# Stages ahead of the experts interleaved by chunk, with one reciprocal for each group of chunks

### What is the reference?

```python
# tokenizer: 64 images of 49 patches, 768 inputs each, 128 features
x = patches @ W_patch + b_patch + pos_embed
coords, spinor = x @ W_coord + b_coord, x @ W_spinor + b_spinor     # 8 and 4 columns
x = (coords @ W_embed + b_embed) * sum(spinor ** 2) + x
h = layernorm(x, ln_gamma, ln_beta) @ W_out + b_out
# minimal GRU over the 49 patches of an image
f, i, hp = split(layernorm(h) @ W.T + b, 3)
diff = softplus(-f) - softplus(-i)
F, I = sigmoid(-diff), sigmoid(diff)
g = where(hp >= 0, hp + 0.5, sigmoid(hp))
s_t = F_t * s_(t-1) + I_t * g_t                  # s_0 = 1e-6; the reference does it in logarithms
h = h + s
# router and experts
n = layernorm(h)
w = softmax(n @ router_w + router_b)             # 4 weights for each token
h = h + sum_e w_e * expert_e(n)                  # encoder, attention, two LSTMs, gated decoder, layernorm
```

### What does the change do?

The stages ahead of the experts become a pipeline. Each engine's program is written out in an order in which the next chunk's step stands beside the last chunk's, and the GRU, its scan, the addition of its result and the last layer norm run in two halves of four chunks, the second half's early steps placed between the first half's late ones. A layer norm's variance is now summed with a weight matrix (`pick`) that is zero but for one column, so that each chunk of a group of 4 or 8 lands on one row of a common bank. The group then has one square root and one reciprocal of 4x392 or 8x392, and a further product with a repeated column of the identity (`spread`) puts the chunk's row on all 128 partitions; the multiplication reads it from PSUM. So 5 reciprocals stand for 24, and three products per layer norm and chunk for two.

The coordinate and spinor products of the tokenizer become one. In the GRU, min(f, 0) and min(i, 0) are taken by VectorE straight from PSUM, |f| and |i| by ScalarE; GpSimd's additions go, and the difference of softplus is formed from differences. The candidate is max(hp + 0.5, sigmoid(hp)) in place of max(hp, 0) + sigmoid(min(hp, 0)). The router's 32 transposes become one of 98x128, and in the decoders the product of 392 columns per chunk becomes four of 98 columns, each with its own weights. The first chunks' patches are loaded each by itself. At four places TensorE has products of bf16 with no use of their results (`idle`).

```diff
+VAR_STEPS = "var sqrt recip"
...
+PATCH_PARTS = [(0, 1), (1, 2), (2, 4), (4, 6), (6, 8)]
+START_WARMING, GROUP_WARMING, SCAN_WARMING, ROUTE_WARMING = 26, 10, 20, 10
...
+        rstd = [lstm_sb[0:rows, tw + 776 + k * CH:tw + 776 + (k + 1) * CH]
+                for k, rows in enumerate((STREAMS, NCH, STREAMS, STREAMS, STREAMS))]
...
-        def routes(c):
-
-            return routed[32 * (c // 2):32 * (c // 2) + 32, (c % 2) * CH:(c % 2 + 1) * CH]
+        def routes(c, g):
+            rows = slice(32 * (c // 2), 32 * (c // 2) + 32)
+            at = 4 * (c % 2) + g
+            return sel_sb[rows, at:at + 1].broadcast_to([32, P]), routed[rows, :]
+        def spread(s, rows):
+            return ident[0:rows, s:s + 1].broadcast_to([rows, P])
...
+            def idle(count, b):
+                for _ in range(count):
+                    mm(ps[:, b, :], avg_bf[:, 0:P], avg_bf.unsqueeze(1).broadcast_to([P, 2, 2 * P]))
+            def square_mean(st, c, b, n, row, squares, first, last):
+                pe.wait_ge(st[c].sem, st[c].after(0, "square"))
+                return mm(bank(b, rows=n), pick[:, NCH - 1 - row:NCH - 1 - row + n], squares, first, last)
...
+            def tok_spread(c):
+                g, rows = c // STREAMS, (STREAMS, NCH)[c // STREAMS]
+                pe.wait_ge(va[g].sem, va[g].after(0, "recip"))
+                mm(bank(2 * (c % 4) + 1), spread(c % 4, rows), rstd[g]).then_inc(tk[c].sem, 1)
...
+            def pre(k, s):
+                pe.wait_ge(gr[s].sem, gr[s].after(0, ("norm", "fmin", "imin")[k]))
+                if k:
+                    pe.wait_ge(ga[s].sem, ga[s].after(0, ("fabs", "iabs")[k - 1]))
+                mm(own(s), tile(tok["wg"], k, P), gru_space[s][0]).then_inc(gr[s].sem, 1)
...
+            def fin_variances(g, part):
+                for s in part:
+                    last = square_mean(fi, s, g - 3, STREAMS, s % 4, fin_space[s], s == part[0], s == part[-1])
+                last.then_inc(va[g].sem, 1)
...
+            embed(0)
+            embed(1)
+            coordinates(0)
+            embed(2)
+            coordinates(1)
+            manifold(0)
...
+            tok_mean(7)
+            for s in S4:
+                gru_mean(s)
+            for c in LATE4:
+                square_mean(tk, c, 1, NCH, c - STREAMS, tok_space[c % 4][1], c == STREAMS, False)
+            for s in S4:
+                last = square_mean(gr, s, 1, NCH, STREAMS + s, gru_space[s][1][:, 0:CH], False, s == 3)
+            last.then_inc(va[1].sem, 1)
+            idle(GROUP_WARMING, 7)
+            for s in S4:
+                gru_spread(s)
+                tok_spread(STREAMS + s)
...
+            fin_variances(3, S8[0:4])
+            idle(SCAN_WARMING, 2)
+            for s in LATE4:
+                fin_mean(s)
+            fin_variances(4, S8[4:8])
             for s in S8:
-                mm(bank(s), avg[:, :], acc[:, chunk(s)]).then_inc(gr[s].sem, 1)
-            for s in S8:
-                pe.wait_ge(gr[s].sem, gr[s].after(0, "square"))
-                mm(bank(s), avg[:, :], gru_space[s][1]).then_inc(gr[s].sem, 1)
-            for part in (S8[:4], S8[4:]):
-                for need, k in (("norm", 0), ("fbias", 1), ("ibias", 2)):
-                    for s in part:
-                        pe.wait_ge(gr[s].sem, gr[s].after(0, need))
-                        mm(bank(s), tile(tok["wg"], k, P), gru_space[s][0]).then_inc(gr[s].sem, 1)
-
-
-            pe.wait_ge(scan, SCAN)
-            for s in S8:
-                mm(bank(s), avg[:, :], acc[:, chunk(s)]).then_inc(fi[s].sem, 1)
-            for s in S8:
-                pe.wait_ge(fi[s].sem, fi[s].after(0, "square"))
-                mm(bank(s), avg[:, :], fin_space[s][0]).then_inc(fi[s].sem, 1)
+                fin_spread(s)
...
+            idle(ROUTE_WARMING, 7)
             pe.wait_ge(ro.sem, ro.after(0, "weight"))
-            for g in range(RG):
-                s, at = g * RT // CH, g * RT % CH
-                last = pe.transpose(ps[0:E, s, at:at + RT], logit[:, g * E:(g + 1) * E], ident[0:RT, 0:RT])
-            last.then_inc(ro.sem, 1)
+            pe.transpose(ps[:, 1, 0:RT], logit, ident[0:RT, 0:RT]).then_inc(ro.sem, 1)
...
-                        mm(bank(2 * s + 1), sel_sb[32 * (c // 2):32 * (c // 2) + 32, :], routes(c)).then_inc(de[c].sem, 1)
+                        for g in range(CH // RT):
+                            picks, weights = routes(c, g)
+                            last = mm(ps[:, 2 * s + 1, g * RT:(g + 1) * RT], picks, weights)
+                        last.then_inc(de[c].sem, 1)
...
+            def group_recip(g):
+                dve.wait_ge(va[g].sem, va[g].after(0, "sqrt"))
+                V.reciprocal(rstd[g], rstd[g]).then_inc(va[g].sem, 1)
...
+            def least(k, s):
+                dve.wait_ge(gr[s].sem, gr[s].after(0, ("pref", "prei")[k]))
+                ts(tile(gru_space[s][2], k), own(s), tok["bg"][:, k:k + 1], 0.0, ALU.add, ALU.min).then_inc(gr[s].sem, 1)
+            def least_difference(s):
+                x, ab, pf, re = gru_space[s]
+                dve.wait_ge(gr[s].sem, gr[s].after(0, "imin"))
+                V.tensor_tensor(tile(re, 0), tile(pf, 0), tile(pf, 1), ALU.subtract).then_inc(gd[s].sem, 1)
+            def gate_difference(s):
+                x, ab, pf, re = gru_space[s]
+                dve.wait_ge(ga[s].sem, ga[s].after(0, "ln"))
+                dve.wait_ge(gd[s].sem, gd[s].after(0, "fi"))
+                V.tensor_tensor(tile(re, 1), tile(ab, 0), tile(ab, 1), ALU.subtract).then_inc(gd[s].sem, 1)
+                dve.wait_ge(gr[s].sem, gr[s].after(0, "preh"))
+                dve.wait_ge(gd[s].sem, gd[s].after(0, "logs"))
+                V.tensor_tensor(tile(re, 1), tile(re, 1), tile(re, 0), ALU.subtract).then_inc(gr[s].sem, 1)
+            def gru_gates(s):
+                x, ab, pf, re = gru_space[s]
+                dve.wait_ge(gr[s].sem, gr[s].after(0, "gates"))
+                V.scalar_tensor_tensor(out=x, in0=own(s), scalar=bh5, in1=x, op0=ALU.add,
+                                       op1=ALU.max).then_inc(gr[s].sem, 1)
+                dve.wait_ge(gr[s].sem, gr[s].after(0, "gh"))
+                V.tensor_tensor(mixed[:, N + s * CH:N + (s + 1) * CH], x, tile(ab, 0), ALU.mult).then_inc(gr[s].sem, 1)
+            def scanned(half):
+                n = N // 2
+                part = S8[half * STREAMS:(half + 1) * STREAMS]
+                fs, gs = mixed[:, half * n:(half + 1) * n], mixed[:, N + half * n:N + (half + 1) * n]
+                f0, g0 = (v.rearrange("p (b t) -> p b t", t=T)[:, :, 0] for v in (fs, gs))
+                for s in part:
+                    dve.wait_ge(gr[s].sem, gr[s].before(1))
+                V.scalar_tensor_tensor(out=g0, in0=f0, scalar=H_INIT, in1=g0, op0=ALU.mult,
+                                       op1=ALU.add).then_inc(scan, 1)
+                dve.wait_ge(scan, 3 * half + 1)
+                V.memset(f0, 0.0).then_inc(scan, 1)
+                dve.wait_ge(scan, 3 * half + 2)
+                V.tensor_tensor_scan(memory[:, half * n:(half + 1) * n], fs, gs, 0.0, ALU.mult, ALU.add).then_inc(scan, 1)
+                dve.wait_ge(scan, 3 * half + 3)
+                for s in part:
+                    V.tensor_tensor(acc[:, chunk(s)], acc[:, chunk(s)], memory[:, chunk(s)], ALU.add).then_inc(fi[s].sem, 1)
...
-                recip(gr, 0, s, gru_space[s][2])
-                norm(gr, 0, s, gru_space[s][0], gru_space[s][2], 1)
...
+                gru_gates(s)
+            scanned(0)
+            for s in LATE4:
+                gate_difference(s)
+            for s in S4:
+                fin_center(s)
+            for s in LATE4:
+                gru_gates(s)
+            scanned(1)
+            for s in LATE4:
+                fin_center(s)
+            group_recip(3)
+            group_recip(4)
...
-            V.tensor_tensor_scan(memory[:, 0:N], mixed[:, 0:N], mixed[:, N:2 * N], 0.0, ALU.mult,
-                                 ALU.add).then_inc(scan, 1)
-            dve.wait_ge(scan, 3)
-            V.tensor_tensor(acc[:, :], acc[:, :], memory[:, 0:N], ALU.add).then_inc(scan, 1)
-
-
-            for s in S8:
-                dve.wait_ge(fi[s].sem, fi[s].after(0, "mean"))
-                V.tensor_tensor(xn[:, chunk(s)], acc[:, chunk(s)], bank(s), ALU.subtract).then_inc(fi[s].sem, 1)
-            for s in S8:
-                recip(fi, 0, s, fin_space[s][1])
-                norm(fi, 0, s, xn[:, chunk(s)], fin_space[s][1], 1)
...
+            V.tensor_copy(routed[:, :], ps[:, 1, 0:RT]).then_inc(ro.sem, 1)
...
+            def group_deviation(g, b):
+                rows = rstd[g].shape[0]
+                act.wait_ge(va[g].sem, va[g].after(0, "var"))
+                A(rstd[g], bank(b, rows=rows), ACT.Sqrt, bias=eps[0:rows, 0:1]).then_inc(va[g].sem, 1)
...
+            def size(k, s):
+                act.wait_ge(gr[s].sem, gr[s].after(0, ("fmin", "imin")[k]))
```

(256 more changed lines are left out.)

187 lines of the change are left out of this document (91 added, 96 removed).

### What does the profiler show before the change?

The page is one execution under the profiler, slowest core; times in us unless marked ns, Lnnn a source line. Parts: engine busy times, 40 slices in busy tenths (PEclk is TensorE's granted clock), DMA queues, the critical chain, the costliest instruction groups (busy, mean ns, idle before and its releaser), DMA issues.

```text
span 3234.6 us, 60666 instructions
## 1 busy us (share of the span) xinstructions
PE 2975.5 (92%) x23040; PEld 1791.9 (55%) x23040; DVE 1798.6 (56%) x2808; ACT 1454.0 (45%) x2792; POOL 656.1 (20%) x1081
## 2 busy tenths in 40 slices
PE   8638999999999899999999899999999899999996
PEld 4325863333796773333696783333597784333496
DVE  4673964444365974444355784444465784444455
ACT  2536752222467762222356772222356773222354
POOL 0011531111101541111100451111200452111100
PEclk9758999999999999999999999999999999999998
DMA  3000020000000010000000011000000001000000
GB/s 147 0 0 1 3 104 0 0 0 0 1 1 1 2 74 30 0 0 0 1 1 1 2 61 43 0 0 0 0 1 1 2 28 59 0 0 0 0 1 20
DMA packets 6878, 47.41 MB, mean 15 GB/s; under 512 B 672, under 2 KB 1320, under 8 KB 5032
## 3 DMA queue, kind: packets, MB, share of 16 engines
q1 hardware_dynamic: 6696, 44.83, 3.6%
HBM read 43.23 MB, written 1.61 MB: 14 GB/s over the span
## 4 chain that ended last, share of the span: by engine, by line
PE 76%; DVE 13%; ACT 6%; issue 3%; DMA 0%; POOL 0%; SPq 0%; DVEq 0%; ACTq 0%; POOLq 0%
PE ps L408 75%; DVE memory L967 3%; DVE memory L978 2%; DVE memory L969 2%; DVE memory L790 1%; DVE lstm_sb L944 1%; PE ps L625 1%; ACT memory L1281 1%; ACT memory L1271 1%; DVE memory L359 1%; DVE vbd L359 0%; DVE memory L960 0%; DVE memory L980 0%; ACT L1120 0%; DMA mixed<-in_patches 0%
## 5 line engine op out<-in xcount | busy, mean ns | idle before, releaser
L408 PE MATMUL ps<-lstm_sb,hidden 128*64 128x512 f32 x6272 | 1379.3, 592 | 7.3 <-POOL hidden L1472 7.3
L408 PEld LDWEIGHTS ps<-lstm_sb,hidden 128*64 128x64 f32 x6272 | 443.5, 137 | 793.3 <-issue 682.9
L1318 ACT ACTIVATE hidden<-ps 128x512 f32<-128x512 f32 x196 | 117.0, 597 | 723.6 <-PE ps L408 723.6
L1466 POOL COPY memory<-hidden 128x128 f32 (+1 forms) x196 | 80.3, 410 | 1205.7 <-DVE hidden L1026 1205.7
L1013 DVE TENSOR_TENSOR cell<-cell,hidden 128x256 f32<-128x256 f32 x196 | 83.3, 425 | 330.8 <-ACT hidden L1318 330.8
L1450 POOL TENSOR_TENSOR memory<-memory 128x784 f32<-128x784 f32 x128 | 195.0, 1523 | 258.2 <-DVE memory L980 258.2
L1000 DVE COPY ps<-bias 128x1024 f32<-128x1024 f32 x200 | 243.1, 1217 | 0.4
L408 PE MATMUL ps<-lstm_sb_rounded,hidden_rounded 128*128 128x392 f32 x768 | 228.7, 346 | 2.2 <-ACT memory L1120 2.2
L1015 DVE TENSOR_TENSOR hidden<-hidden 128x256 f32<-128x256 f32 x196 | 83.4, 425 | 210.4 <-ACT hidden L1320 210.4
L408 PE MATMUL ps<-mixed_rounded,hidden_rounded 128*128 128x392 f32 x576 | 175.9, 370 | 20.2 <-DVE memory_rounded L1053 17.9
L408 PE MATMUL ps<-lstm_sb_rounded,dec_sb_rounded 128*128 128x392 f32 x544 | 185.6, 341 | 0.0
(11 more groups left out here) (273 smaller groups left out, 5151.3 us busy)
## 6 DMA issues: line engine op xcount, KB each, us to landing
lstm_sb<-in_lstmw SPq DMA_DIRECT2D x4, 4096.0 KB, 13.6
dec_sb<-in_decw SPq DMA_DIRECT2D x4, 1926.5 KB, 7.1
memory<-in_patches SPq DMA_DIRECT2D x4, 1568.0 KB, 15.4
enc_sb<-in_encw SPq DMA_DIRECT2D x4, 1416.0 KB, 10.9
mixed<-in_patches SPq DMA_DIRECT2D x4, 784.0 KB, 16.0
bias<-in_lstmb SPq DMA_DIRECT2D x4, 512.0 KB, 14.3
out<-acc SPq DMA_DIRECT2D x1, 1568.0 KB, 5.1
lstm_sb<-in_tokw SPq DMA_DIRECT2D x1, 676.5 KB
```

Of the source, the lines that this page charges most:

```text
L408: return pe.matmul(o, l, r, start=start, stop=stop, **kw)
L1318: A(gate[:, 0:2 * DF], ps[:, 2 * par, :], ACT.Sigmoid).then_inc(gates, 1)
```

### How long did it take before?

| | before |
|---|---|
| median of 3 runs | 3236.74 us |
| profiled execution | 3236.4 us, span 3234.6 us |
| busy in the span: PE, DVE, ACT, POOL | 92%, 56%, 45%, 20% |
| mean granted TensorE clock | 0.958 |
| the chain of waits, by engine | PE 76%, DVE 13%, ACT 6%, issue 3% |
| first product of the tokenizer starts | 14.25 us |
| first product of the experts' part on the chain | 249.90 us |

### What was predicted before the run?

The first 250 us were taken as bound by waits hopping between engines, the new tokenizer by TensorE, the gates by VectorE and ScalarE. 3236.7 - 80 (earlier experts) - 2 (clock) + 6 (decoders) gave about 3161 us, range 3141 to 3186.

### Did it help?

Change in run time: -1.6%.

The changed kernel takes 3184.82 us (median of 3 runs, 3180.66 to 3188.68) against 3236.74 us before: ratio 0.9836, 95% interval [0.9817, 0.9855], or 51.9 us less. The forecast was 3161 us with a range up to 3186 us; the direction was right, and the gain was 52 us where 76 were forecast. The time lies 1.2 us inside the range and one of its three runs (3188.68 us) outside it, so that the range held it is in part luck.

The account below looks back on a forecast made before the run.

Parts of the forecast that it names:

- start near 170 us: Experts' start, forecast near 170 instead of 250 us: 80 us less.
- a net 4: From the experts' start on: 6 us given back in the decoder rounds, against perhaps 2 us gained from a warmer clock.
- 176 float32 products at full clock, 116 us: Ahead of the experts: 176 products of 392 columns at 2 x 0.33 us, estimated 116 us of TensorE, most overlapped.
- 49 us of reciprocals, nearly all of it on the chain: Ahead of the experts: 19 of 24 reciprocals at 2.6 us go, 49 us of VectorE, nearly all on the chain of waits.
- ends near 88 us: Tokenizer: bound by TensorE, it ends near 88 us instead of 108.
- end near 145 us: Gates: bound by VectorE and ScalarE at 45 to 50 us each, overlapping the tokenizer's tail, ending near 145 instead of 189.
- 25 instead of 61 us: From the second half's scan to the router's table: 25 us instead of 61, 18 of them saved reciprocals.
- give back 6 us: Eight decoder rounds: eight short instructions replace two per chunk, the last chunk's exposed; 0.5 to 1 us each, 6 in all.
- a warmer clock 2: After the experts' earlier start: perhaps 2 us less from a warmer clock.
- The way to the other side: Decoders: weight loads per 98 columns serialize, 80 us over 32 chunks; half-clock pipeline saves only 60: 3257 us; slower 0.02.

### Why was the prediction right in direction and too high in its gain?

**The main cause of the gain.** The stages ahead of the experts end 53.6 us earlier (196.34 instead of 249.90 us), in two parts of about equal weight: the shorter reciprocals, and all the rest (the order, the halves, the router's single transpose). With 19 of the 24 reciprocals cut to one column in the old order, the kernel took 3206.7 us, 30.0 less than before; with the whole change and 19 unused reciprocals put back it took 3207.6 us, 29.2 less. Alone they sum to 59 us, together they gave 52; the cut of the reciprocals alone did not yet pay for the 24 further products that spread the result.

**The main cause of the shortfall: TensorE's clock.** The experts were to start near 170 us and started at 196.3, 26 us late; behind their start the kernel lost 2 us where a net 4 had been forecast, so 24 were missing in all. The prediction took 176 float32 products at full clock, 116 us, "most of them overlapped", and had VectorE and ScalarE set the pace of the GRU. But the new pipeline keeps TensorE on the chain, and TensorE did not have its full clock. With all thin products of the tokenizer, the GRU and the last layer norm (4 or 8 rows, 4, 8 or 36 columns) padded with zeros to 128 by 128, the same number of them and the same columns streamed, the kernel took 3167.4 us in place of 3184.8: 17.4 of the missing 24 us. The granted clock from the first product to the experts' start rose from 0.81 to 0.91, and the 16 instructions that spread the last norm's reciprocals went from 8.64 to 5.67 us. Padding only the 24 spreading products gave 12.9 us. It is no chance of single executions: all eight padded ones took 3167 to 3175 us, at a mean granted clock of 0.969 to 0.972 over the whole kernel, and all eleven without padding, with or without unused products, 3180 to 3193 us at 0.962 to 0.967. The step that failed is the term of the sum that priced TensorE's work by products at full clock. The rows of the kernel before carried a warning: in the tokenizer, with TensorE busy for 82 of 94 us, the clock was only 0.85, so a busier TensorE was no promise of the full one.

Behind TensorE's wait of 4.97 us for the first scan, eight instructions of the means took 5.31 us, and eight like them behind 20 unused products took 2.89 us:

```profile
149.09 5.31 PE L431 MATMUL ps<-acc,avg 128*128 128x392 f32 x8 [4.97 <-DVE acc L1024]
...
166.18 2.89 PE L431 MATMUL ps<-acc,avg 128*128 128x392 f32 x8
```

The Trainium skill, page "TensorE: Matmul & The Clock Gate", section "Part 1: The HAM clock gate", says that the default is the throttled state and that activity releases it. These rows agree. Waits are not the whole of it. From 71 to 92 us TensorE was busy for 20.46 of 21.00 us, and the clock fell to 0.67 all the same, though it had stood at 1.00 from 42 to 71 us with thin products among the full ones there too. The Trainium skill, same page, section "HAM oscillation — how this bites in real kernels", has TensorE's gaps bring the clock down. By that rule alone the stretch from 71 to 92 us should be at the full clock, and the padding should change nothing. Here the measurement decides: what the products fill of the array counted too. Where the clock falls is not fixed by that. With only the spreading products padded, and with no unused products and no padding, that stretch had the full clock; the latter run lost it in the next one, where the spreading of 8 rows took 10.81 us.

**"49 us of reciprocals, nearly all of it on the chain".** This reading of the kernel before was wrong. Its chain of waits holds 16 of the 24 reciprocals, and 13 of the 19 that went: 33 us. With those 19 shortened and nothing else changed, the experts started 32.9 us earlier, and the kernel took 30.0 us less. How much of the missing 24 us lies here can't be said, as the sum went by the ends of the stages and not by this term.

**The tokenizer "ends near 88 us".** The last chunk was stored at 109.8 us, with the early half of the GRU already mixed in; in the padded run at 100.9 us. The stages overlap now, so the end of this one says little about the time of the whole.

**The gates "end near 145 us".** The last scan, which waits for them, started at 162.1 us, and at 150.9 us in the padded run. In the padded run the reason given, that VectorE and ScalarE set the pace, does hold: between 118 and 145 us VectorE was busy for 25.4 and ScalarE for 25.5 of 27 us, TensorE for 14. The clock was 11 of the 17 us; what the other 6 are was not shown.

**From the last scan to the experts "25 instead of 61 us".** From the last scan's start it took 34.3 us, and 27.4 us with the padded products. The forecast took savings off the old 61 us and named nothing that would be added. But before the change the logits of a chunk (1.49 us) fitted under the next reciprocal, with 1.62 us to spare:

```profile
233.41 1.49 PE L408 MATMUL ps<-lstm_sb,xn 128*98 128x4 f32 x8 [1.62 <-DVE xn L795]
```

Without reciprocals between them the 64 instructions of all chunks stood in a row, 10.83 us at the lower clock and 6.53 us when it was higher. With unused reciprocals put back ahead of the norms, the last two chunks' logits again took 1.49 us each, behind waits of 1.4 us. A saved step uncovered what it had hidden.

**The decoders "give back 6 us" and a warmer clock 2.** The direction was right and the size too large. Four products of 98 columns for one of 392 held up the next product by 0.21 to 0.36 us more in each expert's second round and not at all in its first, where that product waits for ScalarE: 1.3 us in all. The experts' part of the span grew by 2.0 us (2984.7 to 2986.7), so no gain from a warmer clock shows in it. The three earlier chunks' instructions took 2.55 us for 1.90 and fitted into the wait, as TensorE still waited 0.57 us after them in all eight rounds, against 1.23 before. The way to the other side, a weight load for each 98 columns at over 2.5 us per chunk, is refuted: the last chunk's eight instructions took 2.03 us, and nothing had to wait for the earlier chunks'.

**What stays open.** Padding accounts for 17.4 of the 24 us. The rest lies, by the traces and not by runs of their own, in the gates and in the logits' row. Of the change's parts only the reciprocals were timed apart; the order, the router's single transpose, the halved scan and the work taken from GpSimd were not. The products whose results are unused made no difference that can be measured: without all of them the kernel took 3186.6 us, without the router's alone 3186.3.

### What carries over to other kernels?

When work moves from VectorE to TensorE, price TensorE by the granted clock of the stretch it goes to, not at full speed, and look at how much of the array its products fill: here zeros added to thin products gave back 17.4 us on top of a gain of 51.9, although they took from two products the chance to run side by side. Before you call a step's time saved, count how often it stands in the chain of waits: here 13 of 19 reciprocals did, and that count gave the 33 us that a run measured. Where a slow step stands between independent pieces of another engine's work, ask what it hides: once it is gone, that work stands in a row on the chain. Split such a change into its parts at the start; a part put back (reciprocals) and a part done alone told their shares within a few us.

### What did the runs show of the hardware?

- A reciprocal of 392 columns took 2.58 to 2.60 us on 4 rows as on 128.
- With products of few rows or columns among the full ones, TensorE's granted clock fell to 0.67 while it was busy for 20.46 of 21.00 us. With zeros to 128 by 128 the clock over the part ahead of the experts was 0.91 for 0.81, and the kernel was 17.4 us faster for no less work.
- Two float32 products of 392 columns on rows 0 to 7 and 32 to 35 took 0.93 us together, and 1.48 us when both were padded to 128 rows.
- 26 unused products that ended 4 us before the tokenizer's first left that one below full clock: 5.48 us for 8 instructions, 2.80 us for a later 8; with no unused products at all it was 5.57 us, and 4.79 us in the kernel before.
- The executions of one kernel differ with their mean granted clock: the four without the router's unused products took 3180.28, 3181.06, 3191.54 and 3193.15 us at 0.967, 0.966, 0.962 and 0.962, the changed kernel's three 3180.66, 3184.82 and 3188.68 us at 0.967, 0.965 and 0.964.
